# The stream's additions, the variance's copy and GpSimd's power: another place in VectorE's and GpSimd's order

## The chip, the cores and the metric

The kernel runs on one core of one Trainium2 chip. The metric is the device time of one execution in microseconds. Of a core's engines, TensorE multiplies matrices, VectorE and GpSimd do arithmetic on tensors, ScalarE applies functions and copies, and SyncE issues the transfers. Each engine works through its own queue in order; they wait for one another through semaphores.

## The reference

Eight sequences of 512 rows and 128 columns (float32) go through one layer: causal attention with 16 heads, a sum with the input, a layer norm; then a block of depth 6, a sum and a second layer norm. The block takes nearly all of the time:

```
for i in range(DEPTH):     # 6
    x = attn_layer(shift_tokens(x), Wqkv[i], q_scale[i], k_scale[i], Wo[i]) + x
    x = ffn_layer(shift_tokens(x), ln_g[i], ln_b[i], W1[i], b1[i], W2[i], b2[i]) + x
```

`attn_layer` projects to 16 heads of 64, divides each head's query and key by its norm and scales it, turns them by position (rotary tables of cosine and sine with a scale), attends within windows of 32 rows and the window before, and multiplies by `Wo`. `ffn_layer` takes the layer norm of its input, multiplies by `W1`, splits in two halves `a` and `gate`, and multiplies `a * gelu(gate)` by `W2`.

## The kernel before

After the first attention (some 585 us of the span) the block runs as one long pipeline. An iteration is one sequence in one layer: 6 x 8 = 48 iterations. Each has eight units (`u` = 0 to 7): two halves of the heads times four blocks of 128 rows. `step(n)` of every engine handles unit `n`, and pieces of the units before it: scores and maxima of unit n - 2, results of unit n - 3. The order of the work is written out by hand: the order of calls in each engine's `step`, and a table of spots in `ff(n, spot)`, which puts the pieces of the feed-forward of an earlier iteration between them. A piece has a step `v` counted from the beginning of the next iteration (`feeds`), and a spot within the step. `v` = 4 is the step with `u` = 4 of the next iteration; "step 4" and "step 5" below are these.

What a step holds, with the names used below:

- TensorE: projections of q and k, then of v; the scores (line 1109); the product of probabilities and values (1121); transposes (908) of keys and queries, of the results and of the probabilities; and feed-forward pieces, among them the last part of the product with `Wo` (1164), the centring product `dev` (1213), which subtracts the mean, and the transposes of `frs`, broadcast. `dev` waits for the second addition to the stream (`y_added`).
- ScalarE: `raw` (526) and `sq` (531), a copy and a square of the projected q and k; the exponential; copies out of PSUM.
- VectorE: `mx` (767) and `sm` (771), the scores' maxima and the subtraction; `on` (779), the results times the reciprocal sums; `ss` (785), the sums of `sq`; `lsum` and `rl`, the probabilities' sums; `cos` (794) and `add` (801), the two parts of the rotation; `qkr` (813), the rotated values times the reciprocal norm.
- GpSimd: `sin` (404), `raw` times the sine table, which waits for `raw`, the table and the `add` of the unit before; `cl` (412), a clamp of `ss`; `rn` (415), the power -1/2 of it, which `qkr` waits for.

In step 4 VectorE adds the attention's output to the stream, in two halves (847, 848). In step 5 it copies the variance out of PSUM with epsilon added, `fv` (852), and GpSimd takes its power -1/2, `frs` (397); TensorE spreads `frs` for `fxn` (857), the normalised input, in step 6. Once a layer GpSimd also makes the next table (388), a product of the same shape as `sin`, behind `rn`.

Of the kernel before, what the change touches and what calls it, by code (L numbers as in the profile page):

```python
# [23 lines left out]
ALU = mybir.AluOpType  # L24
# [8 lines left out]
NT = T // P  # L33
# [93 lines left out]
def build(nc, x, wq1_d, wk1_d, wv1_d, wqkv_d, qs_d, ks_d, wo_d, lng_d, lnb_d, w1_d, b1_d, w2_d, b2_d,  # L127
          rot_d, masks_d, ident_d, parts_d, out):
    with ExitStack() as ctx:
# [236 lines left out]
        @block.gpsimd  # L366
        def _(pool):
            pool.memset(stream[:], 0.0).then_inc(zeroed, 1)
            pool.memset(kT[:], 0.0).then_inc(zeroed, 1)
            pool.memset(ones[:], 1.0).then_inc(zeroed, 1)  # L370
            pool.memset(mean_w[:], 1.0 / C).then_inc(zeroed, 1)
            pool.memset(neghalf[:], -0.5).then_inc(zeroed, 1)
            pool.memset(wq1, 0.0).then_inc(zeroed, 1)
            pool.memset(wk1, 0.0).then_inc(zeroed, 1)
            pool.memset(v1, 0.0).then_inc(zeroed, 1)
            pool.memset(mnat, 0.0).then_inc(zeroed, 1)
            pool.wait_ge(zeroed, 9)
            pool.memset(v1[:, :, :, D1:D1 + 1], 1.0).then_inc(zeroed, 1)
            with pool.Fori(0, B) as b:
                pool.wait_ge(ln1_chain, b * 5 + 3)  # L380
                pool.tensor_tensor(rs1[:], vv1[:], neghalf[:, 0:NT], ALU.pow).then_inc(rs1_done, 1)

            def make_table(l):
                pool.wait_ge(qks_in, l * 32 + 32)
                pool.wait_ge(consts_in, 16 * N_CONST)
                need(pool, cos_done, (l - 1) * PER_LAYER)
                need(pool, sin_done, (l - 1) * PER_LAYER)
                pool.tensor_tensor(tab[:, l % 2], rot[:], qks[:].unsqueeze(1).broadcast_to([P, NT * 2, 2 * D]),
                                   ALU.mult).then_inc(tab_done, 1)

            def step(n):
                l, b, it, u, hf, j = unit_of(n)
                for f, v in feeds(n):
                    if v == 5:
                        pool.wait_ge(fv_done, f + 1)
                        need(pool, bc_done, f)
                        pool.tensor_tensor(frs[:], fv[:], neghalf[:, 0:NT], ALU.pow).then_inc(frs_done, 1)
                if n >= N:
                    return

                pool.wait_ge(raw_done, n + 1)
                pool.wait_ge(tab_done, l + 1)
                need(pool, add_done, n)
                pool.tensor_tensor(qs_.rearrange("p (a h) d -> p a h d", a=2),  # L404
                                   raw.rearrange("p (a h) d -> p a h d", a=2),
                                   tab[:, l % 2, 2 * j + 1, :].rearrange("p (a o d) -> p a o d", a=2, o=1)
                                   .broadcast_to([P, 2, HH, D]),
                                   ALU.mult).then_inc(sin_done, 1)

                pool.wait_ge(red_done, n + 1)  # L410
                need(pool, rn_done, n)
                pool.tensor_scalar(cl[:], ss[:], 1e-24, None, ALU.max).then_inc(clamp_done, 1)  # L412
                pool.wait_ge(clamp_done, n + 1)
                need(pool, norm_done, n)
                pool.tensor_tensor(rn[:], cl[:], neghalf[:], ALU.pow).then_inc(rn_done, 1)  # L415
                if l + 1 < DEPTH and b == 1 and u == 6:
                    make_table(l + 1)

            make_table(0)
            pool.tensor_tensor(center[:], ident[:], mean_w[:], ALU.subtract).then_inc(center_ready, 1)  # L420
            pool.wait_ge(stream_in, 2 * B)
            pool.wait_ge(tab_done, 1)
            for k, part in enumerate((vB[0:64, :, 1], vB[64:128, :, 0], vA[0:64, :, 1], vA[64:128, :, 0], vA[:, 0])):
                need(pool, v_zeroed, k)
                pool.memset(part, 0.0).then_inc(v_zeroed, 1)
            pool.wait_ge(v_zeroed, 5)
            for n in range(N + LAG):
                step(n)
            with pool.Fori(0, B) as b:
                pool.wait_ge(fin_var, b + 1)  # L430
                pool.tensor_tensor(rs1[:], vv1[:], neghalf[:, 0:NT], ALU.pow).then_inc(fin_rs, 1)
# [202 lines left out]
        def _(dve):  # L634
# [125 lines left out]
            def step(n):  # L760
                l, b, it, u, hf, j = unit_of(n)
                m2, m3 = n - 2, n - 3
                ff(n, 0)
                if 0 <= m2 < N:

                    dve.wait_ge(s_done, m2 + 1)
                    nc.vector.tensor_reduce(mx[:], SB_.rearrange("p (h k) -> p h k", k=2 * WIN), AX.X,  # L767
                                            ALU.max).then_inc(max_done, 1)
                    dve.wait_ge(max_done, m2 + 1)
                    need(dve, exp_done, m2)  # L770
                    nc.vector.tensor_tensor(sm[:], SB_.rearrange("p (h k) -> p h k", k=2 * WIN),  # L771
                                            mx[:].unsqueeze(2).broadcast_to([P, HH, 2 * WIN]),
                                            ALU.subtract).then_inc(sub_done, 1)
                if 0 <= m3 < N:

                    dve.wait_ge(pv_done, m3 + 1)
                    dve.wait_ge(rl_done, m3 + 1)
                    need(dve, ot_done, m3)
                    nc.vector.tensor_tensor(on[:], OB.rearrange("p (h d) -> p h d", d=D),  # L779
                                            rl[:].unsqueeze(2).broadcast_to([P, HH, D]), ALU.mult).then_inc(o_done, 1)  # L780
                if n < N:

                    dve.wait_ge(sq_done, n + 1)
                    need(dve, clamp_done, n)
                    nc.vector.tensor_reduce(ss[:], sq, AX.X, ALU.add).then_inc(red_done, 1)  # L785
                if u < UNITS - 1:
                    sums(m2)
                ff(n, 1)
                if n < N:

                    dve.wait_ge(raw_done, n + 1)
                    dve.wait_ge(tab_done, l + 1)
                    need(dve, norm_done, n)
                    nc.vector.tensor_tensor(qc.rearrange("p (a h) d -> p a h d", a=2),  # L794
                                            raw.rearrange("p (a h) d -> p a h d", a=2),
                                            tab[:, l % 2, 2 * j, :].rearrange("p (a o d) -> p a o d", a=2, o=1)
                                            .broadcast_to([P, 2, HH, D]),
                                            ALU.mult).then_inc(cos_done, 1)
                    dve.wait_ge(cos_done, n + 1)
                    dve.wait_ge(sin_done, n + 1)  # L800
                    nc.vector.tensor_tensor(qc.rearrange("p h (t f) -> p h t f", t=2),  # L801
                                            qc.rearrange("p h (t f) -> p h t f", t=2),
                                            qs_.rearrange("p h (t f) -> p h t f", t=2)[:, :, ::-1, :],
                                            ALU.add).then_inc(add_done, 1)
                if u == UNITS - 1:
                    sums(m2)
                ff(n, 2)
                if n < N:

                    dve.wait_ge(rn_done, n + 1)  # L810
                    dve.wait_ge(add_done, n + 1)
                    need(dve, qt_done, n)
                    nc.vector.tensor_tensor(qkr[:], qc, rn[:].unsqueeze(2).broadcast_to([P, 2 * HH, D]),  # L813
                                            ALU.mult).then_inc(norm_done, 1)
# [18 lines left out]
            def ff(n, spot):  # L833

                for f, v in feeds(n):
                    l, bb = f // B, f % B
                    lo, hi = stream[0:64, batch(bb, PAD, T)], stream[64:128, batch(bb, PAD + 1, T)]
                    if (v, spot) == (3, 0) and bb == 0:
                        dve.wait_ge(bias_done, l + 1)
                        need(dve, h_done, f * NF)  # L840
                        for c, m in ((slice(0, 2), P), (slice(2, 3), FCH[2])):
                            for i, own in ((0, b1a), (1, b1g)):
                                nc.vector.tensor_tensor(be[0:m, i, c], F1[0:m, i * NF:(i + 1) * NF][:, c], own[0:m, c, l],
                                                        ALU.add).then_inc(be_done, 1)
                    if (v, spot) == (4, 0):
                        dve.wait_ge(y_half, 2 * f + 2)
                        nc.vector.tensor_tensor(lo, FB[0:64, :], lo, ALU.add).then_inc(y_added, 1)
                        nc.vector.tensor_tensor(hi, FB[64:128, :], hi, ALU.add).then_inc(y_added, 1)
                    if (v, spot) == (5, 0):
                        dve.wait_ge(var_done, f + 1)  # L850
                        need(dve, frs_done, f)
                        nc.vector.tensor_scalar(fv[:], FB[:, 0:NT], EPS, None, ALU.add).then_inc(fv_done, 1)
# [438 lines left out]
```

## Time and profile before

| what | value |
|---|---|
| median of 3 runs | 4056.77 us (4056.23 to 4074.14) |
| the profiled execution | 4065.69 us, of which the span is 4063.9 us |
| TensorE matmul | 3803.4 us busy, 94% of the span |
| VectorE | 3516.5 us, 87% |
| ScalarE | 2949.0 us, 73% |
| GpSimd | 2339.6 us, 58% |
| DMA engines | a share of 0.2 to 0.3 over most of the span |

Busy shares are means over the whole span; TensorE's ends are modelled, so its share is not a share of its best rate. The span's first seventh is the first attention; from there on the shares are even. The granted TensorE clock is at nine tenths or more of full speed from the second slice of the pipeline to the last but one. What a piece costs is read from the timeline of its own step: at each operation, how long its engine stood idle before it and who released it. One execution is profiled; its iterations repeat nearly to the hundredth of a microsecond, so the rows below are taken from one of them, near 2050 us.

### The profile page before, as it was taken

To read this page: it belongs to the slowest core of one execution; us is meant where nothing else is said; L and a number is where in the kernel's file an instruction comes from. 1 tells how busy PE (TensorE), PEld (TensorE's weight loads), DVE (VectorE), ACT (ScalarE), POOL (GpSimd) and SP (SyncE) were. 2 spreads that over 40 slices of the span, in tenths; PEclk is the share of its full clock that TensorE was granted. 3 is DMA by queue.
4 is the path that set the end of the run, shared out by engine and by line. 5 is a ranking of instruction groups with operands and counts; after the bars stand their busy time and mean duration, and the time that the engine had idled before them with its cause. 6 is when DMAs were issued, how large, how long until landed. Compare 5 with 4: busy or idle time off the path is not lost.

```text
span 4063.9 us, 104655 instructions
## 1 busy us (share of the span) xinstructions
PE 3803.4 (94%) x39020; PEld 2328.5 (57%) x39020; DVE 3516.5 (87%) x4720; ACT 2949.0 (73%) x4841; POOL 2339.6 (58%) x1242
## 2 busy tenths in 40 slices
PE   7887868999999999999999999999999999999995
PEld 3444435666666666666666666666666666666663
DVE  5656658999999999999999999999999999999995
ACT  4444446878777787877778777877778787777873
POOL 1000026766666666667666666666676666666662
PEclk9889989999999999999999999999999999999997
DMA  2000002222232222222222222222222222222221
GB/s 66 3 5 3 3 12 57 59 59 61 59 82 62 59 59 60 74 72 58 60 60 60 80 64 59 61 58 69 77 59 59 60 59 76 68 60 60 60 59 34
DMA packets 282819, 224.92 MB, mean 55 GB/s; under 512 B 68342, under 2 KB 275828, under 8 KB 282356
## 3 DMA queue, kind: packets, MB, share of 16 engines
q1 hardware_dynamic: 282356, 218.70, 21.2%
q8 instruction: 297, 4.87, 0.5%
q14 instruction: 166, 1.36, 0.1%
HBM read 21.33 MB, written 2.10 MB: 6 GB/s over the span
## 4 chain that ended last, share of the span: by engine, by line
issue 42%; POOL 34%; DVE 14%; PE 5%; ACT 4%; POOLq 0%; DVEq 0%; ACTq 0%
POOL rn L415 17%; POOL heads_qk L404 15%; DVE heads_qk L794 3%; DVE heads_qk L801 3%; DVE mx L767 2%; POOL cl L412 2%; DVE lsum L820 1%; PE banks L1109 1%; DVE on L779 1%; PE banks L1157 1%; DVE qkr L813 1%; DVE fh L830 1%; ACT kT L585 1%; DVE sm L771 1%; ACT fg L599 1%
## 5 line engine op out<-in xcount | busy, mean ns | idle before, releaser
L404 POOL TENSOR_TENSOR heads_qk<-heads_qk,tab 128x1024 f32<-128x1024 f32 x384 | 1016.2, 2646 | 427.2 <-ACT heads_qk L526 427.0
L415 POOL TENSOR_TENSOR rn<-cl,neghalf 128x16 f32<-128x16 f32 x384 | 1127.4, 2936 | 32.0
L1086 PE MATMUL banks<-wqkv,stream 128*128 128x512 f32 x1536 | 727.7, 596 | 1.8 <-ACT stream L474 1.3
L549 ACT ACTIVATE pr<-sm 128x512 f32<-128x512 f32 x384 | 242.3, 631 | 441.3 <-DVE sm L771 440.8
L813 DVE TENSOR_TENSOR qkr<-heads_qk,rn 128x1024 f32<-128x1024 f32 x384 | 487.3, 1269 | 59.9 <-POOL rn L415 55.5
L526 ACT ACTIVATE heads_qk<-banks 128x1024 f32<-128x1024 f32 x384 | 393.3, 1024 | 195.6 <-PE banks L1086 191.1
L585 ACT ACTIVATE kT<-banks 64x512 f32<-64x512 f32 x768 | 451.6, 588 | 70.1 <-PE banks L908 60.1
L801 DVE TENSOR_TENSOR heads_qk<-heads_qk 128x1024 f32<-128x1024 f32 x384 | 470.4, 1225 | 15.4 <-POOL heads_qk L404 2.3
L785 DVE TENSOR_REDUCE ss<-heads_qk 128x16 f32<-128x1024 f32 x384 | 464.4, 1209 | 8.0 <-ACT heads_qk L531 8.0
L794 DVE TENSOR_TENSOR heads_qk<-heads_qk,tab 128x1024 f32<-128x1024 f32 x384 | 466.4, 1215 | 0.8 <-issue 0.8
L908 PEld LDWEIGHTS banks<-ident,qkr 128*128 128x128 f32 x3072 | 352.2, 141 | 187.2 <-issue 168.5
L1109 PEld LDWEIGHTS banks<-kT,qT 128*32 128x32 f32 x12288 | 312.0, 109 | 236.4 <-issue 221.4
L412 POOL TENSOR_SCALAR cl<-ss 128x16 f32<-128x16 f32 x384 | 98.4, 256 | 563.7 <-DVE ss L785 563.6
L908 PE MATMUL banks<-ident,qkr 128*128 128x128 f32 x3072 | 405.2, 275 | 16.0 <-DVE qkr L813 16.0
L1109 PE MATMUL banks<-kT,qT 128*32 128x128 f32 x12288 | 415.1, 276 | 4.2 <-ACT banks L565 0.3
L489 ACT ACTIVATE p_vwin<-banks 128x256 f32<-128x256 f32 (+3 forms) x512 | 199.8, 439 | 289.4 <-PE banks L978 287.1
L1121 PE MATMUL banks<-qv,pT 128*32 128x128 f32 x6144 | 403.3, 273 | 0.7 <-ACT pT L575 0.7
L1121 PE MATMUL banks<-p_vwin,pT 128*32 128x128 f32 x6144 | 403.2, 273 | 0.0
L767 DVE TENSOR_REDUCE mx<-banks 128x8 f32<-128x512 f32 x384 | 264.8, 690 | 153.0 <-PE banks L1109 150.1
L1164 PE MATMUL banks<-oT,wo 128*128 128x512 f32 x768 | 394.5, 606 | 0.0
L1092 PE MATMUL banks<-wqkv,stream 128*128 128x512 f32 x768 | 393.6, 594 | 0.0
L531 ACT ACTIVATE heads_qk<-banks 128x1024 f32<-128x1024 f32 x384 | 393.2, 1024 | 0.0
(135 smaller groups left out, 7047.8 us busy)
## 6 DMA issues: line engine op xcount, KB each, us to landing
p_vwin<-vn SPq DMA_DIRECT2D x1536, 64.0 KB, 2.1
qv<-vn SPq DMA_DIRECT2D x768, 64.0 KB, 2.1
qv<-vn SPq DMA_DIRECT2D x1344, 32.0 KB, 1.9
wqkv<-in_L_ffn_Wqkv_dram SPq DMA_DIRECT2D x12, 768.0 KB, 5.2
wo<-in_L_ffn_Wo_dram SPq DMA_DIRECT2D x6, 512.0 KB, 4.2
xin<-in_L_attn_x_dram SPq DMA_DIRECT2D x8, 256.0 KB, 2.8
w<-in_L_ffn_W_dram SPq DMA_DIRECT2D x6, 341.0 KB, 3.3
out_dram<-y SPq DMA_DIRECT2D x4, 256.0 KB, 2.3
```

The costliest lines, as they stand in the source:

```text
L404: pool.tensor_tensor(qs_.rearrange("p (a h) d -> p a h d", a=2), raw.rearrange("p (a h) d -> p a h d", a=2), tab[:, l % 2, 2 * j + 1, :].r ...
L415: pool.tensor_tensor(rn[:], cl[:], neghalf[:], ALU.pow).then_inc(rn_done, 1)
L585: nc.scalar.activation(kT[rows, :, r, PAD + mj * P:PAD + (mj + 1) * P], KB[rows, :].rearrange("p (h t) -> p h t", t=P), ACT.Copy).then_inc ...
L785: nc.vector.tensor_reduce(ss[:], sq, AX.X, ALU.add).then_inc(red_done, 1)
L794: nc.vector.tensor_tensor(qc.rearrange("p (a h) d -> p a h d", a=2), raw.rearrange("p (a h) d -> p a h d", a=2), tab[:, l % 2, 2 * j, :].r ...
L801: nc.vector.tensor_tensor(qc.rearrange("p h (t f) -> p h t f", t=2), qc.rearrange("p h (t f) -> p h t f", t=2), qs_.rearrange("p h (t f) - ...
L813: nc.vector.tensor_tensor(qkr[:], qc, rn[:].unsqueeze(2).broadcast_to([P, 2 * HH, D]), ALU.mult).then_inc(norm_done, 1)
L908: return nc.tensor.transpose(dst, src, ident[:])
L1086: last = nc.tensor.matmul(QK[:, i, :], stream[:, batch(b, at, P)], wqkv[:, i * INNER + hf * 512:i * INNER + hf * 512 + 512], start=True, s ...
L1109: last = nc.tensor.matmul(SB_[32 * w:32 * w + 32, h * P:(h + 1) * P].rearrange("p (r k) -> p r k", r=2), qT[:, h, 32 * w:32 * w + 32], kT[ ...
L1121: last = nc.tensor.matmul(OB[32 * w:32 * w + 32, h * P:(h + 1) * P].rearrange("p (r d) -> p r d", r=2), pT[:, h, 32 * w:32 * w + 32], v[:, ...
L1164: last = nc.tensor.matmul(FB, wo[:, c, :], oT[:, c, :], start=(c == 0), stop=(c == 7))
```

## The change

VectorE's two additions of step 4 and its `fv` of step 5 move from spot 0, the front of the step, to a new spot 3, behind `on` and ahead of `ss`. GpSimd's `frs` moves from ahead of `sin` to behind it, ahead of `cl`; `sin` becomes a function of its own. A second wait on the same value of `red_done` stands ahead of `cl` in every step. TensorE's, ScalarE's and SyncE's orders stay as they are.

```
--- GpSimd
-            def step(n):
+            def sines(n):
                 l, b, it, u, hf, j = unit_of(n)
-                for f, v in feeds(n):
...
-                if n >= N:
-                    return
-
                 pool.wait_ge(raw_done, n + 1)
...
+            def step(n):
+                l, b, it, u, hf, j = unit_of(n)
+                if n < N:
+                    sines(n)
+                for f, v in feeds(n):
+                    if v == 5:
+                        pool.wait_ge(fv_done, f + 1)
+                        need(pool, bc_done, f)
+                        pool.tensor_tensor(frs[:], fv[:], neghalf[:, 0:NT], ALU.pow).then_inc(frs_done, 1)
+                if n >= N:
+                    return
+
+                pool.wait_ge(red_done, n + 1)
                 pool.wait_ge(red_done, n + 1)
--- VectorE
                                             rl[:].unsqueeze(2).broadcast_to([P, HH, D]), ALU.mult).then_inc(o_done, 1)
+                ff(n, 3)
                 if n < N:
...
-                    if (v, spot) == (4, 0):
+                    if (v, spot) == (4, 3):
...
-                    if (v, spot) == (5, 0):
+                    if (v, spot) == (5, 3):
```

VectorE's row in step 4 before the change, from `qkr` of the step before to `ss`:

```order
L813 TENSOR_TENSOR qkr<-heads_qk,rn 128x1024
L847 TENSOR_TENSOR stream<-banks,stream 64x512
L848 TENSOR_TENSOR stream<-banks,stream 64x512
L767 TENSOR_REDUCE mx<-banks 128x8
L771 TENSOR_TENSOR sm<-banks,mx 128x512
L779 TENSOR_TENSOR on<-banks,rl 128x512
L785 TENSOR_REDUCE ss<-heads_qk 128x16
```

VectorE's row in step 4 now (line numbers are those of the changed kernel):

```order
L819 TENSOR_TENSOR qkr<-heads_qk,rn 128x1024
L772 TENSOR_REDUCE mx<-banks 128x8
L776 TENSOR_TENSOR sm<-banks,mx 128x512
L784 TENSOR_TENSOR on<-banks,rl 128x512
L853 TENSOR_TENSOR stream<-banks,stream 64x512
L854 TENSOR_TENSOR stream<-banks,stream 64x512
L791 TENSOR_REDUCE ss<-heads_qk 128x16
```

The two additions to `stream` went from behind `qkr` to between `on` and `ss`.

VectorE's row in step 5 before the change, again from `qkr` to `ss`:

```order
L813 TENSOR_TENSOR qkr<-heads_qk,rn 128x1024
L852 TENSOR_SCALAR fv<-banks 128x4
L767 TENSOR_REDUCE mx<-banks 128x8
L771 TENSOR_TENSOR sm<-banks,mx 128x512
L779 TENSOR_TENSOR on<-banks,rl 128x512
L785 TENSOR_REDUCE ss<-heads_qk 128x16
```

VectorE's row in step 5 now:

```order
L819 TENSOR_TENSOR qkr<-heads_qk,rn 128x1024
L772 TENSOR_REDUCE mx<-banks 128x8
L776 TENSOR_TENSOR sm<-banks,mx 128x512
L784 TENSOR_TENSOR on<-banks,rl 128x512
L858 TENSOR_SCALAR fv<-banks 128x4
L791 TENSOR_REDUCE ss<-heads_qk 128x16
```

The copy `fv` went from ahead of `mx` to between `on` and `ss`.

GpSimd's row in step 5 before the change, from `rn` of step 4 to `rn` of step 5:

```order
L415 TENSOR_TENSOR rn<-cl,neghalf 128x16
L397 TENSOR_TENSOR frs<-fv,neghalf 128x4
L404 TENSOR_TENSOR heads_qk<-heads_qk,tab 128x1024
L412 TENSOR_SCALAR cl<-ss 128x16
L415 TENSOR_TENSOR rn<-cl,neghalf 128x16
```

GpSimd's row in step 5 now:

```order
L420 TENSOR_TENSOR rn<-cl,neghalf 128x16
L396 TENSOR_TENSOR heads_qk<-heads_qk,tab 128x1024
L410 TENSOR_TENSOR frs<-fv,neghalf 128x4
L417 TENSOR_SCALAR cl<-ss 128x16
L420 TENSOR_TENSOR rn<-cl,neghalf 128x16
```

The `sin` product, ahead of which `frs` stood, now follows `rn` directly, and `frs` stands between it and `cl`.

## Rows read from the trace of the kernel before

**Rows 1.** Page, costliest groups: busy us, mean ns of one, idle before, releaser.

```profile
L813 DVE TENSOR_TENSOR qkr<-heads_qk,rn 128x1024 f32<-128x1024 f32 x384 | 487.3, 1269 | 59.9 <-POOL rn L415 55.5
...
L412 POOL TENSOR_SCALAR cl<-ss 128x16 f32<-128x16 f32 x384 | 98.4, 256 | 563.7 <-DVE ss L785 563.6
```

**Rows 2.** Timeline, VectorE, steps 4 to 6: start us, us, engine, line, operation, [idle].

```profile
2042.39 0.68 DVE L847 TENSOR_TENSOR stream<-banks,stream 64x512 f32<-64x512 f32 x1 [0.19 <-PE banks L1164]
2043.10 0.70 DVE L848 TENSOR_TENSOR stream<-banks,stream 64x512 f32<-64x512 f32 x1
2043.83 0.69 DVE L767 TENSOR_REDUCE mx<-banks 128x8 f32<-128x512 f32 x1
...
2045.16 0.68 DVE L779 TENSOR_TENSOR on<-banks,rl 128x512 f32<-128x512 f32 x1
2045.76 1.21 DVE L785 TENSOR_REDUCE ss<-heads_qk 128x16 f32<-128x1024 f32 x1
...
2048.97 1.22 DVE L801 TENSOR_TENSOR heads_qk<-heads_qk 128x1024 f32<-128x1024 f32 x1
2050.36 1.23 DVE L813 TENSOR_TENSOR qkr<-heads_qk,rn 128x1024 f32<-128x1024 f32 x1 [0.16 <-POOL rn L415]
2051.50 0.15 DVE L852 TENSOR_SCALAR fv<-banks 128x4 f32<-128x4 f32 x1
2052.29 0.69 DVE L767 TENSOR_REDUCE mx<-banks 128x8 f32<-128x512 f32 x1 [0.64 <-PE banks L1109]
...
2054.22 1.21 DVE L785 TENSOR_REDUCE ss<-heads_qk 128x16 f32<-128x1024 f32 x1
...
2058.82 1.23 DVE L813 TENSOR_TENSOR qkr<-heads_qk,rn 128x1024 f32<-128x1024 f32 x1 [0.17 <-POOL rn L415]
...
2060.56 0.69 DVE L767 TENSOR_REDUCE mx<-banks 128x8 f32<-128x512 f32 x1
```

**Rows 3.** Timeline, GpSimd, the same stretch.

```profile
2047.06 0.25 POOL L412 TENSOR_SCALAR cl<-ss 128x16 f32<-128x16 f32 x1 [2.63 <-DVE ss L785]
2047.39 2.93 POOL L415 TENSOR_TENSOR rn<-cl,neghalf 128x16 f32<-128x16 f32 x1
2051.73 1.01 POOL L397 TENSOR_TENSOR frs<-fv,neghalf 128x4 f32<-128x4 f32 x1 [1.41 <-DVE fv L852]
2052.71 2.36 POOL L404 TENSOR_TENSOR heads_qk<-heads_qk,tab 128x1024 f32<-128x1024 f32 x1
2055.52 0.25 POOL L412 TENSOR_SCALAR cl<-ss 128x16 f32<-128x16 f32 x1 [0.46 <-DVE ss L785]
...
2059.10 3.17 POOL L404 TENSOR_TENSOR heads_qk<-heads_qk,tab 128x1024 f32<-128x1024 f32 x1 [0.32 <-ACT heads_qk L526]
```

**Rows 4.** Timeline, TensorE: scores, centring product, transposes of frs.

```profile
2042.28 1.08 PE L1109 MATMUL banks<-kT,qT 128*32 128x128 f32 x32
...
2046.39 1.02 PE L1213 MATMUL banks<-stream,center 128*128 128x512 f32 x2
...
2051.15 1.08 PE L1109 MATMUL banks<-kT,qT 128*32 128x128 f32 x32
...
2054.86 0.60 PE L908 MATMUL banks<-ident,frs 128*128 128x128 f32 x4
...
2058.75 1.08 PE L1109 MATMUL banks<-kT,qT 128*32 128x128 f32 x32
```

**Rows 5.** Timeline, ScalarE: the copy raw of step 5.

```profile
2049.61 1.02 ACT L526 ACTIVATE heads_qk<-banks 128x1024 f32<-128x1024 f32 x1
```

**Rows 6.** Timeline, VectorE: two long qkr, at the first unit and later.

```profile
599.46 3.35 DVE L813 TENSOR_TENSOR qkr<-heads_qk,rn 128x1024 f32<-128x1024 f32 x1 [2.83 <-POOL rn L415]
...
724.75 3.38 DVE L813 TENSOR_TENSOR qkr<-heads_qk,rn 128x1024 f32<-128x1024 f32 x1 [0.16 <-POOL rn L415]
```

**Rows 7.** Timeline, GpSimd, at the same two places.

```profile
599.39 2.33 POOL L404 TENSOR_TENSOR heads_qk<-heads_qk,tab 128x1024 f32<-128x1024 f32 x1
...
724.69 2.36 POOL L388 TENSOR_TENSOR tab<-rot,qks 128x1024 f32<-128x1024 f32 x1
```

More of the change, by code:

```diff
@@ L389, in make_table @@
                                    ALU.mult).then_inc(tab_done, 1)
-            def step(n):
+            def sines(n):
                 l, b, it, u, hf, j = unit_of(n)
-                for f, v in feeds(n):
[L394 to L397, printed above, removed]
-                if n >= N:
-                    return
                 pool.wait_ge(raw_done, n + 1)
```

## The prediction

> **What bounds the kernel now.** I read the page's groups of instructions first, then one iteration in the timelines of VectorE, GpSimd, TensorE and ScalarE. Names: an iteration is eight steps, u = 0 to 7, one unit of work each; "sin", "cl" and "rn" are GpSimd's three operations of a step, "mx, on, ss, add, qkr" are VectorE's. Step 4 is the one with the two additions to the stream, step 5 the one with the variance's copy fv and its power frs. In the groups the reader is to see two waits: GpSimd's cl waited 563.6 us in all for VectorE's ss, and qkr waited 55.5 us for GpSimd's rn [rows 1]. So the two engines pass the work to each other once a step: ss, cl, rn, qkr, then VectorE's front part up to the next ss.
>
> In step 4 VectorE runs qkr, both additions, mx, on and ss nearly without a gap, and GpSimd's cl stood idle for 2.63 us until that ss [rows 2, 3]. In step 5 cl was again released by ss, after 0.46 us of idleness, although sin had been held back until 2052.71 by frs, which itself waited 1.41 us for fv [rows 3]. So GpSimd's late sin in step 5 cost nothing: sin ended at 2055.07, ss at 2055.43 and cl started at 2055.52. Whatever moves ss moves rn, and so the next step.
>
> **Step 4: the additions.** They go from ahead of mx to between on and ss, so they stay inside the chain from qkr to ss. What they free is small: mx began at 2043.83, but TensorE's scores ended at 2042.28 + 1.08 = 2043.36 [rows 4], and mx follows scores by 0.06 (2051.15 + 1.08 = 2052.23, mx at 2052.29, rows 2 and 4). So mx comes at 2043.42, 0.41 earlier, no more. From there by start-to-start distances [rows 2]: mx to on 1.33, on to its successor 0.60, first addition to second 0.71, second to its successor 0.73. That puts on at 2044.75, the additions at 2045.35 and 2046.06, ss at 2046.79 instead of 2045.76: **1.03 us later**. The 1.44 us of the additions is now paid in full, where before 1.03 of it lay beside the scores that mx waits for anyway.
>
> TensorE's centring product (dev) waits for the second addition, which now ends at 2046.76; it starts at 2046.82 instead of 2046.39, 0.43 later [rows 4]. Behind it in TensorE's queue stand the probabilities' transposes, the next projections and the next scores, which therefore also come 0.43 later. ScalarE's copy raw of step 5, which follows the projection, moves from 2049.61 to 2050.04 and ends at 2051.06 [rows 5].
>
> cl follows ss's end by 0.09, rn follows cl by 0.33 and takes 2.93, so rn ends 4.56 us after ss started (2045.76 to 2050.32, rows 2 and 3): now at 2051.35. Next qkr is due 0.04 later, at 2051.39.
>
> **Step 5: GpSimd's order.** Before, frs stood between rn and sin, so sin began 2.35 us after qkr (2052.71 against 2050.36), when qkr was over. Now sin stands right behind rn. Its three waits: raw ends at 2051.06; add ended 4.43 us after ss started (2045.76 to 2050.19, rows 2), so 2051.22 now; GpSimd starts 0.08 to 0.09 after its releaser ends [rows 2, 3]. Sin is ready at 2051.30 or 2051.31, about 0.04 before rn ends, and so starts as rn ends, while qkr starts 0.04 after that end.
>
> That meeting is in the trace. At 599.39 a sin began 0.07 ahead of qkr at 599.46, that is 0.03 before its rn was over, if qkr starts 0.04 after that: qkr took **3.35 us** instead of 1.23 [rows 6, 7]. At 724.69 GpSimd's table product of the same form began 0.06 ahead of qkr, which took 3.38 [rows 6, 7]. In the other order sin is the one that pays: at 2059.10 it began 0.28 behind qkr and took 3.17 instead of 2.36, while qkr kept its 1.23 [rows 2, 3]. So with sin first qkr costs 2.13 more (the mean of 3.35 and 3.38, less 1.23), and before the change the frs in front of sin kept the two apart in every step 5.
>
> The Trainium skill says of this, in SBUF — State Buffer, section Who interferes with whom: "Issue order, not op shape, decides who blocks"; a VectorE operation with two SBUF inputs and a GpSimd operation that reads SBUF take turns on a shared interface, and the later one stands still. By that rule this change would make qkr wait out sin; the trace agrees in both orders, with 3.35 against 1.23 us for qkr.
>
> The path after it: qkr from 2051.39 lasts 3.36, mx may start 0.08 before its end (the pipelining that these rows show: qkr 2050.36 + 1.23, fv at 2051.50), so at 2054.67. The scores, at 2051.58 + 1.08 + 0.06 = 2052.72, are ready long before. mx is 2.38 us later than its 2052.29. Then mx to on 1.33, on to fv 0.60, fv to ss 0.08 to 0.13 (fv is busy for 0.15; bounds nothing and 0.15), which adds some 0.10: ss at 2056.70, **2.48 us later** than 2054.22. frs, ready at 2056.60 + 0.15 + 0.08 = 2056.83, runs 1.01 beside ss and ends at 2057.84; cl is due at 2056.70 + 1.21 + 0.09 = 2058.00. So frs is free by 0.16; if that cover were gone, it would cost at most 1.01. GpSimd's second wait on the same semaphore ahead of cl is met as soon as the first is; sin with three waits starts as soon after its releaser (0.08) as cl with two does (0.09), so I take nothing, between -0.02 and +0.02 a step.
>
> TensorE's next late piece is frs's transposes, at 2057.84 + 0.06 = 2057.90 instead of 2054.86; the scores of step 6 came 3.89 after them (2058.75, rows 4), so by 2061.79 now, and mx could follow at 2061.79 + 1.08 + 0.06 = 2062.93. VectorE brings mx at 2060.56 + 2.48 = 2063.04 [rows 2], so these scores are not late, with 0.1 us to spare.
>
> **Sum.** Everything from step 6 on is 2.48 us later an iteration, and every path from step 4 to step 6 goes through one of these delays. There are 6 x 8 = 48 iterations, and each one's additions run in the iteration behind it; the last time falls in the drain, without a unit of work, so 47 x 2.48 = 117 us. On the profiled execution's 4065.69 us that gives 4182; on the median of the runs, 4056.77, it gives 4173. The median is what the changed kernel will be compared with, and the profiled run lies 9 above it, inside the spread of the runs (4056.23 to 4074.14).
>
> **Rivals.**
> - **Sin loses the race.** If sin starts after qkr, as at 2059.10, sin pays and qkr keeps 1.23. Then mx is bound by the scores, at 2052.72 (+0.43), fv adds 0.10 and ss is 0.53 to 0.54 late: 47 x 0.54 = 25, 4082. For it: sin's readiness, 0.04 before rn's end, is a difference of sums of hundredths. Against it: sin would have to be 0.09 later than worked out to fall behind qkr, and it won at 0.06 and 0.07.
> - **Faster: the chain of waits at its word.** If sin in step 5 were the bound, with ss only seeming so, then taking frs out from in front of it frees 2052.71 - 2050.32 = 2.39, less the 1.01 that frs still takes ahead of cl: 1.38 x 47 = 65, 3992. It decides if cl would have been held by sin had ss come earlier. Against it: sin ended 0.45 before cl started, and ss is the later one.
> - **No change.** The 0.54 is swallowed, by VectorE's idle time ahead of mx, such as the 0.64 of step 5 [rows 2], and sin loses the race: 4057. Against it: that idle time is TensorE's scores, which move along.
> - That the change doesn't take place can be left out: the orders above show it on both engines.
>
> **How the numbers follow.** Forecast 0.80, sin loses 0.10, faster 0.05, no change 0.05. The forecast's own range: below, 1.8 us an iteration (a shorter overlap), 85 us, 4141; above, 2.9 with the scores of step 6 binding or frs in part uncovered, 136 us, and the 9 us by which runs differ, 4202. The rivals lie outside, 0.20 together: range 4140 to 4205. About 0.5% (20 us) is what a measurement of this kernel can tell from no change. Slower by more holds the forecast and the lost race (4082 is 0.6%), 0.90; within 0.05; faster 0.05.
>
> **What would show it.** In step 4: mx 0.4 earlier against TensorE's scores, ss some 1.0 later, TensorE idle before dev until the second addition. In step 5: sin starting within 0.1 of rn's end, qkr at about 3.36 in 47 iterations, so qkr's mean of 1269 ns [rows 1] at about 1530 (1269 + 47 x 2130 / 384); frs beside ss and cl still released by ss. An iteration goes up by 2.5. The prediction is wrong if qkr keeps 1.23 there, or if cl waits for frs.

## The result, and the profile after

The changed kernel takes 4220.21 us (median; 4210.84 to 4229.01) beside 4058.19 us for the kernel before in the same comparison: a ratio of 1.0386, with a 95% interval of 1.0361 to 1.0411. It is slower by 162 us. The forecast was 4173, and 4220 lies 15 above the upper end of its range. The profiled execution took 4229.01 us, the longest of the six.

The page after, the span and the two groups that answer to [rows 1]:

```profile
span 4227.2 us, 104656 instructions
...
L819 DVE TENSOR_TENSOR qkr<-heads_qk,rn 128x1024 f32<-128x1024 f32 x384 | 593.3, 1545 | 81.2 <-POOL rn L420 76.7
...
L417 POOL TENSOR_SCALAR cl<-ss 128x16 f32<-128x16 f32 x384 | 98.9, 257 | 623.7 <-DVE ss L791 623.6
```

qkr has 106 us more of work (593.3 against 487.3) although nothing in it was changed, and it waits 21 us longer for rn. The timeline of VectorE after, steps 4 to 6 of an iteration, answers to [rows 2]:

```profile
2040.58 0.69 DVE L772 TENSOR_REDUCE mx<-banks 128x8 f32<-128x512 f32 x1 [1.17 <-PE banks L1115]
...
2042.51 0.67 DVE L853 TENSOR_TENSOR stream<-banks,stream 64x512 f32<-64x512 f32 x1
2043.21 0.70 DVE L854 TENSOR_TENSOR stream<-banks,stream 64x512 f32<-64x512 f32 x1
2043.94 1.22 DVE L791 TENSOR_REDUCE ss<-heads_qk 128x16 f32<-128x1024 f32 x1
...
2047.15 1.22 DVE L807 TENSOR_TENSOR heads_qk<-heads_qk 128x1024 f32<-128x1024 f32 x1
2048.61 3.40 DVE L819 TENSOR_TENSOR qkr<-heads_qk,rn 128x1024 f32<-128x1024 f32 x1 [0.23 <-POOL rn L420]
2052.04 0.69 DVE L772 TENSOR_REDUCE mx<-banks 128x8 f32<-128x512 f32 x1
...
2053.97 0.15 DVE L858 TENSOR_SCALAR fv<-banks 128x4 f32<-128x4 f32 x1
2054.04 1.21 DVE L791 TENSOR_REDUCE ss<-heads_qk 128x16 f32<-128x1024 f32 x1
...
2058.70 1.23 DVE L819 TENSOR_TENSOR qkr<-heads_qk,rn 128x1024 f32<-128x1024 f32 x1 [0.23 <-POOL rn L420]
...
2060.44 0.68 DVE L772 TENSOR_REDUCE mx<-banks 128x8 f32<-128x512 f32 x1
```

The timeline of GpSimd after, the same stretch ([rows 3]):

```profile
2045.31 0.25 POOL L417 TENSOR_SCALAR cl<-ss 128x16 f32<-128x16 f32 x1 [3.67 <-DVE ss L791]
2045.64 2.93 POOL L420 TENSOR_TENSOR rn<-cl,neghalf 128x16 f32<-128x16 f32 x1
2048.55 2.38 POOL L396 TENSOR_TENSOR heads_qk<-heads_qk,tab 128x1024 f32<-128x1024 f32 x1
2054.20 1.01 POOL L410 TENSOR_TENSOR frs<-fv,neghalf 128x4 f32<-128x4 f32 x1 [3.27 <-DVE fv L858]
2055.40 0.25 POOL L417 TENSOR_SCALAR cl<-ss 128x16 f32<-128x16 f32 x1 [0.19 <-DVE ss L791]
```

Sin (L396) stands without a gap behind rn, begins 0.06 ahead of qkr, and qkr takes 3.40. In 57 of the 384 steps qkr takes over 3 us, a "long qkr" below, against 8 before: 47 of them are the step 5 of an iteration. The other 10, and the 8 before, each begin 0.06 or 0.07 behind a sin or a table product as well.

**Where the 163 us between the two profiled executions are.** I took the distance from each iteration's first addition to the next, 46 of them without the drain. The usual one (the distance a third of the way up from the shortest) went from 70.39 to 73.12, up by 2.73: 46 x 2.73 = 126. What single iterations take above the usual one summed to 10.0 before and 32.9 after: 23 more. The first addition of all came at 712.75 instead of 700.06, 13 later; this point also lies at 691.07 and 703.42 in the profiles of two experiments below, so I put no cause to it. The rest, 2, lies in the drain, the work behind the last additions.

The 23 us go with the granted TensorE clock. In none of before's 46 distances is it below 1.00; after, it is 0.95 to 0.98 in 16 of them, and these lie 27.2 us in all above the usual iteration. The same 16 lay 6.6 above it before, so 21 of the 23 us are theirs. Busy times of four stretches of 4 us in a longer iteration, after: length, busy us of TensorE (with its matmuls), of its weight load, of VectorE, ScalarE and GpSimd, the granted TensorE clock, DMA share, GB/s:

```profile
2121.70:2125.70 4.00, 2.71 (x72) 2.43 (x73) 3.94 (x2) 1.71 (x3) 2.35 (x1) 1.00 0.11 29
2125.70:2129.70 4.00, 3.00 (x16) 2.37 (x15) 3.93 (x8) 3.02 (x6) 2.11 (x3) 0.64 0.33 84
2129.70:2133.70 4.00, 4.00 (x9) 1.93 (x8) 3.67 (x4) 0.85 (x2) 2.08 (x1) 0.51 0.17 41
2133.70:2137.70 4.00, 4.00 (x72) 2.52 (x71) 1.97 (x4) 2.98 (x4) 2.37 (x1) 1.00 0.01 4
```

The timeline of TensorE there, and VectorE's mx behind it:

```profile
2125.18 1.09 PE L914 MATMUL banks<-ident,qkr 128*128 128x128 f32 x8 [1.29 <-DVE qkr L819]
2127.23 1.11 PE L914 MATMUL banks<-ident,on 128*128 128x128 f32 x4 [0.95 <-DVE on L784]
...
2130.15 3.61 PE L1092 MATMUL banks<-wqkv,stream 128*128 128x512 f32 x4
...
2135.69 0.69 DVE L772 TENSOR_REDUCE mx<-banks 128x8 f32<-128x512 f32 x1 [2.05 <-PE banks L1115]
```

TensorE stood idle for 1.29 us for the long qkr (2121.73 to 2125.13) and for 0.95 behind it (where qkr is short, as in step 5 of experiment 1, it is none and 0.24); the granted clock fell at 2126.79 and was 0.51 in the third stretch, about its lower level of 1.2 GHz. The projection (L1092) took 3.61 where it takes 1.88 at 1.00, the scores came late, and mx stood idle for them for 2.05. That iteration lasted 75.62 instead of 73.12. In all 16 the clock falls 1.66 to 2.52 us behind the end of a long qkr of step 5; in the other 30 the same two idle times leave it at 1.00, as in 2052 to 2056. So the rows show where the clock falls; they don't show why in those 16.

### The profile page after: what moved, and what is told of

Its sections match the earlier page's. It is cut to its first block, busy times and chain, and to the rows that moved or that the text cites. A ratio compares the mean times of both kernels' runs of the same rounds, so it can differ in the third digit from the quotient of the medians.

```text
span 4227.2 us, 104656 instructions
## 1 busy us (share of the span) xinstructions
PE 3850.0 (91%) x39020; PEld 2358.1 (56%) x39020; DVE 3624.3 (86%) x4720; ACT 2955.8 (70%) x4841; POOL 2330.7 (55%) x1242
## 4 chain that ended last, share of the span: by engine, by line
PE 49%; issue 28%; DVE 8%; POOL 8%; ACT 7%; DVEq 0%; POOLq 0%; ACTq 0%
PE banks L914 9%; PE banks L1092 9%; PE banks L1170 8%; PE banks L1115 7%; POOL rn L420 6%; PE banks L1127 5%; PE banks L1098 4%; PE banks L1176 3%; DVE mx L772 2%; DVE qkr L819 2%; PE banks L1167 2%; ACT kT L590 2%; PE banks L1163 1%; ACT L554 1%; ACT banks L570 1%
## 5 line engine op out<-in xcount | busy, mean ns | idle before, releaser
L396 POOL TENSOR_TENSOR heads_qk<-heads_qk,tab 128x1024 f32<-128x1024 f32 x384 | 1002.8, 2612 | 445.2 <-ACT heads_qk L531 445.1
L1092 PE MATMUL banks<-wqkv,stream 128*128 128x512 f32 x1536 | 737.7, 603 | 1.9 <-ACT stream L479 1.3
L819 DVE TENSOR_TENSOR qkr<-heads_qk,rn 128x1024 f32<-128x1024 f32 x384 | 593.3, 1545 | 81.2 <-POOL rn L420 76.7
```

The lines of the kernel that those rows point to most:

```text
L1092: last = nc.tensor.matmul(QK[:, i, :], stream[:, batch(b, at, P)], wqkv[:, i * INNER + hf * 512:i * INNER + hf * 512 + 512], start=True, s ...
```

## The experiments

All are compared with the kernel before, run beside them; its median was 4055 to 4066 us there, so that a difference between two experiments holds to some 10 us. "Usual" is the usual iteration as above (70.39 before). I had two theories. **Meeting**: sin begins ahead of qkr in step 5, and qkr pays for it; without that the change costs little. **Place**: the additions' and the copy's new place is what costs, whatever sin does. The letters A to F in the expectations mean what each expectation says of them.

**1. The change without its second wait.**

```
                 pool.wait_ge(red_done, n + 1)
-                pool.wait_ge(red_done, n + 1)
                 need(pool, rn_done, n)
```

> The change without the second wait on red_done ahead of cl. Theory A: qkr waiting out sin in step 5 is the main cost (47 x 2.1 us and more), the second wait costs 0.06 us in each step where cl is on the chain. Then qkr stays at 3.4 us in step 5, cl follows ss by 0.09 again instead of 0.15, a quiet iteration goes from 73.12 to about 72.87 us, and the time is about 4195 to 4205. Rival B: the second wait is what lets sin get ahead of qkr, since it moves rn later and not sin; then qkr keeps 1.23 in step 5 and the time is about 4083.

Measured: 4094.59 us, ratio 1.0073 [1.0059, 1.0088]; usual 70.99; 9 long qkr. This expectation's theory A, 4195 to 4205, failed, and its rival B (about 4083) came near: the wait that I had priced at nothing was worth 126 us (4220 less 4095). Timeline of both engines in step 5:

```profile
2055.50 2.93 POOL L419 TENSOR_TENSOR rn<-cl,neghalf 128x16 f32<-128x16 f32 x1
...
2057.07 1.22 DVE L806 TENSOR_TENSOR heads_qk<-heads_qk 128x1024 f32<-128x1024 f32 x1
...
2058.47 3.46 POOL L396 TENSOR_TENSOR heads_qk<-heads_qk,tab 128x1024 f32<-128x1024 f32 x1
2058.47 1.22 DVE L818 TENSOR_TENSOR qkr<-heads_qk,rn 128x1024 f32<-128x1024 f32 x1 [0.17 <-POOL rn L419]
```

Sin and qkr begin in the same hundredth, and now sin pays (3.46) while qkr keeps 1.22. Sin is 0.18 behind the add's end (2057.07 + 1.22 = 2058.29), not 0.08.

**2. The second wait alone, on the kernel before.**

```
                 pool.wait_ge(red_done, n + 1)
+                pool.wait_ge(red_done, n + 1)
                 need(pool, rn_done, n)
```

> The kernel before with the second wait on red_done alone. Theory A: cl follows ss by 0.15 instead of 0.09 in all steps; about half of them have cl on the chain, so some 0.25 us an iteration, 12 us in all, about 4070. Rival C (as forecast): the wait is met as soon as the first is and costs nothing, 4058. Upper end, if every step pays: 384 x 0.06 = 23, 4081.

Measured: 4075.01, 1.0029 [1.0019, 1.0039]; usual 70.46. cl starts 0.15 behind ss's end instead of 0.09. So by itself the wait costs 0.07 in a usual iteration, 3 us in all, and 9 to 12 us in the whole time (difference of the medians, ratio); the 126 us are not its own price but that of the order which it turns.

**3. The second wait in step 4 only**, 47 waits in all.

```
-                pool.wait_ge(red_done, n + 1)
+                if any(v == 4 for f, v in feeds(n)):
+                    pool.wait_ge(red_done, n + 1)
                 pool.wait_ge(red_done, n + 1)
```

> The change, with the second wait on red_done in step 4 alone, 47 waits instead of 384. Theory A: rn of step 4 ends 0.06 later against sin's readiness, which is all that sin needs to win; qkr 3.4 in step 5, a quiet iteration about 73.05, 4205 to 4220. Rival F: the waits add up over the steps, so an eighth of their cost remains: 4094 + 16 = 4110.

Measured: 4202.25, 1.0376 [1.0357, 1.0395]; usual 73.04; 53 long qkr, 46 of them in step 5. One wait ahead of one cl an iteration brings nearly the whole loss:

```profile
2023.28 2.93 POOL L421 TENSOR_TENSOR rn<-cl,neghalf 128x16 f32<-128x16 f32 x1
...
2026.19 2.37 POOL L396 TENSOR_TENSOR heads_qk<-heads_qk,tab 128x1024 f32<-128x1024 f32 x1
2026.25 3.39 DVE L820 TENSOR_TENSOR qkr<-heads_qk,rn 128x1024 f32<-128x1024 f32 x1 [0.23 <-POOL rn L421]
```

It makes rn end 0.06 later, which moves qkr; sin hangs on the add, 0.17 to 0.18 behind its end here as in experiment 1, and so is first.

**4. The whole change, with sin of step 5 made to wait for qkr.**

```
             def sines(n):
+                if any(v == 5 for f, v in feeds(n)):
+                    pool.wait_ge(norm_done, n)
                 pool.wait_ge(raw_done, n + 1)
```

> The changed kernel whole, second wait and all, but sin of step 5 also waits for qkr of step 4 to end (norm_done). Theory A (the second wait costs by letting sin get ahead of qkr): qkr 1.23 in step 5 again, a quiet iteration about 71.1 us as in the run without the second wait (70.99), 4095 to 4105. Rival F (the second wait costs by itself, or through TensorE's clock): stays above 4180.

Measured: 4101.91, 1.0122 [1.0105, 1.0140]; usual 71.10. Sin stands still for 1.34 us, qkr is back at 1.23, and of the 162 us over the kernel before 47 are left (4101.91 less 4055.00):

```profile
2065.58 1.23 DVE L821 TENSOR_TENSOR qkr<-heads_qk,rn 128x1024 f32<-128x1024 f32 x1 [0.23 <-POOL rn L422]
2066.88 2.37 POOL L398 TENSOR_TENSOR heads_qk<-heads_qk,tab 128x1024 f32<-128x1024 f32 x1 [1.34 <-DVE qkr L821]
```

**5. The additions alone**, on the kernel before (spot 3 for the additions, fv and frs where they were).

```
+                ff(n, 3)
...
-                    if (v, spot) == (4, 0):
+                    if (v, spot) == (4, 3):
```

> Only the two additions of step 4 move behind the results' product; fv, frs and the waits as before. Theory A: ss of step 4 1.03 late, the scores of step 5 0.43 late, sin still behind frs and so away from qkr; cl of step 5 0.43 to 0.6 late (sin, held by frs and fv, ends at about the time cl needs GpSimd). 47 x 0.43 to 0.6: 20 to 28 us, 4078 to 4086, and qkr 1.23 throughout. Rival D: the additions themselves carry the loss by another way (TensorE's waiting, the clock): over 4120.

Measured: 4089.17, 1.0064 [1.0051, 1.0077]; usual 71.06, up by 0.67, a little more than the 0.43 to 0.6 expected; no long qkr in step 5.

**6. The copy and the power alone** (fv at spot 3, sin ahead of frs, additions where they were).

```
+                if n < N:
+                    sines(n)
                 for f, v in feeds(n):
...
-                    if (v, spot) == (5, 0):
+                    if (v, spot) == (5, 3):
```

> Only fv moves behind the results' product and frs behind sin; the additions and the waits as before. Theory A: rn of step 4 ends before raw of step 5 does, so sin starts about 0.35 us after qkr and loses: qkr keeps 1.23, sin takes about 3.1, fv adds 0.08 to ss; 4 us, about 4062. Rival E: GpSimd's order alone is enough for the meeting: qkr 3.4 in step 5, 4150 or more.

Measured: 4063.81, 1.0004 [0.9994, 1.0014]; usual 70.46. Sin is released by raw 0.35 behind qkr's start and takes 3.10; that costs nothing. So frs's new place is harmless until the additions make ss, and with it the add, late: the loss needs both halves of the change, and besides them the wait or another order of sin's waits (experiment 8).

**7. Sin's three waits in another order, table first**, on the kernel of experiment 1.

```
-                pool.wait_ge(raw_done, n + 1)
                 pool.wait_ge(tab_done, l + 1)
+                pool.wait_ge(raw_done, n + 1)
                 need(pool, add_done, n)
```

> The change without the second wait; sin's own waits in another order, the table's first, then raw, then add. If GpSimd works its waits off one by one, sin is ready up to 0.06 us sooner and wins the race it lost by nothing (both started at 2058.47 without the second wait): qkr 3.4, 4195 to 4215. If the order of waits doesn't count: as without the second wait, 4094, qkr 1.23.

Measured: 4102.89, 1.0116 [1.0100, 1.0132]; usual 70.97. Sin still ties with qkr (both at 2065.65) and loses; I had expected it to win. The wait that ends last, on the add, was still the last of the three.

**8. The add's wait first, in step 5 alone**, on the kernel of experiment 1.

```
+                if any(v == 5 for f, v in feeds(n)):
+                    need(pool, add_done, n)
+                    pool.wait_ge(raw_done, n + 1)
+                    pool.wait_ge(tab_done, l + 1)
+                else:
...
```

> The change without its second wait (4095 measured), and in step 5 sin's waits stand in the order add, raw, table instead of raw, table, add. The add of step 4 ends last of the three. If what delays sin is that its releasing wait stands last of three (lag 0.18 us behind the add's end measured that way, 0.08 to 0.09 for an operation whose releasing wait stands first), sin is ready some 0.04 us before rn ends, begins ahead of qkr and qkr takes 3.35 to 3.40: an iteration of 73.0 us and 4180 to 4215 in all, the second wait not being needed for the loss. If the order of waits is not the cause, sin and qkr begin together again, sin pays, and the time stays at 4090 to 4105.

Measured: 4196.91, 1.0334 [1.0311, 1.0356]; usual 72.99; 53 long qkr, 46 of them in step 5. The loss is back without the second wait:

```profile
2019.86 2.93 POOL L424 TENSOR_TENSOR rn<-cl,neghalf 128x16 f32<-128x16 f32 x1
...
2021.43 1.22 DVE L811 TENSOR_TENSOR heads_qk<-heads_qk 128x1024 f32<-128x1024 f32 x1
...
2022.76 2.38 POOL L401 TENSOR_TENSOR heads_qk<-heads_qk,tab 128x1024 f32<-128x1024 f32 x1
2022.83 3.39 DVE L823 TENSOR_TENSOR qkr<-heads_qk,rn 128x1024 f32<-128x1024 f32 x1 [0.17 <-POOL rn L424]
```

Sin now starts 0.11 behind the add's end (2022.65), as rn ends, 0.07 ahead of qkr. The same instructions, with three waits in another order, cost 102 us more than in experiment 1.

**9. On the kernel before, the wait that ends last put last**, for cl, rn, sin and frs. For cl:

```
-                pool.wait_ge(red_done, n + 1)
                 need(pool, rn_done, n)
+                pool.wait_ge(red_done, n + 1)
```

> The kernel before with GpSimd's waits in another order: for cl, rn, sin and frs the wait that is met last now stands last (for cl red_done behind rn_done, and so on). If a wait that stands behind the one met last costs 0.06, cl and rn each come 0.06 sooner in every step; the second wait alone changed a quiet iteration by 0.07, so the gain is some 0.1 to 0.2 an iteration: 4048 to 4054. If the order doesn't count: 4058.

Measured: 4089.22, 1.0086 [1.0066, 1.0105], slower where I had hoped for a gain. The usual iteration is 70.64. cl follows ss by 0.16 and rn follows cl by 0.15 (0.09 and 0.08 before). In 56 steps rn itself now takes over 3.2 us, in 3 before.

**10. Three more waits ahead of cl**, on the kernel before.

> The kernel before with three more waits on the same value ahead of cl in every step (one more moved cl from 0.09 to 0.15 us behind ss's end). If each wait that is met already costs 0.06 us, cl follows ss by 0.27 and rn, qkr and the next ss come up to 0.18 later in those steps in which rn is what qkr waits for, some 59.9 us / 384 of idleness ahead of qkr growing by up to 0.18 x 384 = 69 us: 4075 to 4125. If only the first repetition costs (the second and the third are taken while the queue waits), cl follows by 0.15 and the time is that of one more wait, 4065 to 4080.

Measured: 4087.93, 1.0067 [1.0043, 1.0091]. cl follows ss by 0.28 (ss ends at 2016.74 + 1.21):

```profile
2016.74 1.21 DVE L788 TENSOR_REDUCE ss<-heads_qk 128x16 f32<-128x1024 f32 x1
...
2018.23 0.25 POOL L415 TENSOR_SCALAR cl<-ss 128x16 f32<-128x16 f32 x1 [1.21 <-DVE ss L788]
...
2018.53 1.22 DVE L797 TENSOR_TENSOR heads_qk<-heads_qk,tab 128x1024 f32<-128x1024 f32 x1
2018.56 3.97 POOL L418 TENSOR_TENSOR rn<-cl,neghalf 128x16 f32<-128x16 f32 x1
```

The fourth row is a second meeting of the same kind: rn, late by 0.19, begins 0.03 behind VectorE's cos and takes 3.97 instead of 2.93, in 55 steps. How much of the 27 us is this and how much the later cl, no run tells apart.

**11. cl in two buffers, with its wait for rn left out**, on the kernel before.

```
-        cl = sb("cl", [P, 2 * HH])
+        cl = sb("cl", [P, 2, 2 * HH])
...
-                need(pool, rn_done, n)
-                pool.tensor_scalar(cl[:], ss[:], 1e-24, None, ALU.max).then_inc(clamp_done, 1)
+                pool.tensor_scalar(cl[:, n % 2], ss[:], 1e-24, None, ALU.max).then_inc(clamp_done, 1)
...
```

> The kernel before with cl in two buffers, used in turn, so that cl need not wait for the rn of the step before: only the wait on ss is left ahead of cl. If each wait ahead of cl adds to its start (0.09 us behind ss's end with two waits, 0.15 with three, 0.28 with five), cl follows ss by 0.03 to 0.09 and the time falls by up to 0.06 us in the steps in which qkr waits for rn, some 384 x 0.06 = 23 at most: 4035 to 4060. If it matters which wait stands last (0.16 where it is the one on ss), cl follows ss by 0.16, rn comes 0.07 later, and the loss is that of one more wait, with the cos of step 0 perhaps running into rn as where the order of waits was turned: 4070 to 4095.

Measured: 4063.22, 1.0003 [0.9993, 1.0013]; cl follows ss by 0.09, as with two waits. One wait fewer gains nothing, so neither reading of the waits that I had offered holds in full. No kernel tried here beats the kernel before.

## Why the prediction had the meeting right, in part by luck, and the time wrong

The meeting is the cause of most of it: without it (experiments 1 and 4) 29 and 47 us over the kernel before are left of the 162, and with it brought back by another way (3 and 8) they are 147 and 136. The new place has the small part: the additions alone cost 0.64%.

The forecast's 47 x 2.48 = 116.6 us stand against 163.3 between the two profiled executions. The 47 that it lacks are 9 for the usual iteration, 23 above it, 13 ahead of the first addition and 2 in the drain.

| step of the prediction | forecast, us | measured after, us |
|---|---|---|
| mx to ss in step 4, additions between | 3.37 | 3.36 (2040.58 to 2043.94) |
| ss's end to cl, with the second wait | 0.09 | 0.15 |
| ss to qkr | 4.60 | 4.67 |
| sin ahead of qkr | 0.04 to 0.07 | 0.06 |
| sin behind the add's end, if not held by rn | 0.08 to 0.09 | 0.18 (experiment 1) |
| qkr's length in step 5 | 3.36 | 3.40 |
| qkr to mx | 3.28 | 3.43 |
| mx to ss in step 5 | 2.03 | 2.00 |
| frs done ahead of cl by | 0.16 | 0.19 (2054.20 + 1.01 to 2055.40) |
| qkr's mean | 1.530 | 1.545 |

- **The additions and the cover of frs** went as worked out: ss 3.36 behind mx, mx idle for the scores again (1.17 in step 4), frs beside ss, cl released by ss, and nothing of TensorE late for step 6 where the clock stays at 1.00.
- **The order of sin and qkr: two steps failed, and they cancelled.** "GpSimd starts 0.08 to 0.09 after its releaser ends" was taken from rows in which the releasing wait stood first (ss's for cl, fv's for frs, raw's for sin); for sin behind the add, whose wait stands last of three, it was 0.18, so that sin alone ties with qkr and pays, the rival "sin loses the race" (usual up by 0.60 where it said 0.53 to 0.54; 29 us where it said 25). "I take nothing" for the second wait failed too: 0.06 a step, and it moves rn and qkr but not sin. Sin's lead of 0.06 after is that wait. I gave the rival 0.10 for "a difference of sums of hundredths"; by these rows it was nearer to even, and the right branch was reached by luck.
- **The size of an iteration: 2.73, not 2.48.** The second wait adds 0.06 in step 4 and 0.06 in step 5. "mx may start 0.08 before its end" was wrong: behind the blocked qkr there is no overlap, mx starts 0.03 after its end, which with the 0.04 longer qkr adds 0.15; mx to ss was 0.03 shorter. 2.48 + 0.12 + 0.15 - 0.03 = 2.72. Experiment 8, which has the meeting but not the wait, shows the part without the wait: 72.99 - 70.39 = 2.60, and 2.48 + 0.15 - 0.03 is 2.60.
- **The granted clock was not in the sum**, and that is the largest term that it lacks, 21 us. I priced what TensorE's new idle time costs only in the time of that step. It comes and goes with the long qkr: a clock below 1.00 in 16 of 46 distances after, 15 in experiment 8 and 18 in experiment 3, where qkr is long, against 1 in experiments 1 and 4 each and none before. Those distances lie 27.2, 19.2 and 26.8 us in all above the usual one, against 3.1, 4.5 and 0. The clock of the two in experiments 1 and 4 also falls behind a long qkr, one of the few there (1.97 and 0.78 us behind its end).

The Trainium skill, SBUF — State Buffer, section Who interferes with whom, has it that the order of issue decides which of the two stands still. These runs agree for sin and qkr down to 0.06 us: with a lead of 0.06 or 0.07 for sin, qkr takes 3.38 to 3.41 in step 5; begun together, sin takes 3.46 and qkr 1.22.

## What to carry to other kernels

When two engines are released by the same event and one can block the other, work out who is first to the hundredth, with lags read from rows in which the same waits stand in the same order, and give both orders a real chance where the lead is below 0.1 us. A wait that is already met can shift the start by some hundredths, so adding, dropping or reordering one can turn such a race; if the order matters, fix it by a wait on the other operation (experiment 4), and place that operation where a late start is covered. Price the idle time that a stall leaves on TensorE by rows at the lower clock as well.

## What the runs showed that was not expected

- cl's start behind ss's end by the waits ahead of it: 0.09 with one (experiment 11) or two (before), 0.15 with three, 0.28 with five; 0.16 with two of which the releasing one stands last. Each wait beyond the second adds 0.06 to 0.07. Sin, in the 330 or so steps of a run in which raw releases it, shows the same of the order: it starts 0.08 behind raw's end with raw's wait first of three, 0.13 with it second (experiment 7), 0.17 with it last (experiment 9). Why the first two waits are alike and the order matters stays open.
- rn reads only 128 x 16, and beside a cos that begins 0.3 later (2055.82 in experiment 1) neither pays, nor in 45 steps of the kernel after, where cos begins 0.09 later. Begun within 0.03 of each other, rn takes 1.04 to 1.09 longer while cos keeps its 1.22: experiment 10, cos first; in experiment 9 rn even began 0.02 ahead by its record and took 4.02, so at such distances the recorded starts don't tell which of the two pays:

```profile
1999.20 4.02 POOL L415 TENSOR_TENSOR rn<-cl,neghalf 128x16 f32<-128x16 f32 x1
1999.22 1.22 DVE L794 TENSOR_TENSOR heads_qk<-heads_qk,tab 128x1024 f32<-128x1024 f32 x1
```

- A sin lengthened to 3.10 cost nothing measurable (experiment 6), and behind one of 3.46 cl still followed ss by 0.09 (experiment 1); the same turn on VectorE's side, some 2.1 us, passed to the end in full (a usual iteration of 73.12 against 70.99 in experiment 1).
